# Expert items of a two-layer transformer tower: where TensorE transposes the next item's rows

## The chip, the cores and the metric

The kernel runs on one core of one Trainium2 chip. The metric is the device time of one execution in microseconds (us); smaller is better. The engines of the core run beside each other, each through its own list of instructions in order, and meet only at semaphores: TensorE (PE) multiplies and transposes and writes to the accumulators in PSUM, ScalarE (ACT) and VectorE (DVE) work on tiles, GpSimd (POOL) issues gathers by index, and SyncE (SP) issues the plain transfers.

## The reference, cut to what matters

The tower makes a token state from a small state-space formula and sends it through two blocks, each with attention and a feed-forward part, with a layer norm after every residual sum. The change lies in the feed-forward part of the second block, a mixture of experts over 4096 tokens (16 sequences of 256) of 512 features:

```python
h = _rmsnorm(x, rms_weight)
ht = h.reshape(-1, d)
probs = jax.nn.softmax(ht @ router_w, axis=-1)
topv, topi = jax.lax.top_k(probs, K)          # K = 2 of 8 experts
...
g = jnp.einsum('td,edf->tef', ht, w_gate)
u = jnp.einsum('td,edf->tef', ht, w_up)
eo = jnp.einsum('tef,efd->ted', jax.nn.silu(g) * u, w_down)
moe = jnp.einsum('te,ted->td', w_dense, eo)
sh = jax.nn.silu(ht @ sw_gate) * (ht @ sw_up) @ sw_down
return (moe + sh).reshape(b, s, d)
```

Each expert, and the shared one, takes 512 features to 256 (gate and up) and back to 512 (down).

## The kernel before

The stages follow one another: the token state and the attention and feed-forward part of the first block, the attention of the second, then the router, which computes for every token its two experts and writes token lists; then the **expert items**; and at the end the combination of the experts' outputs with the last layer norm. The items take about a fifth of the time and are the only stage that the change touches.

An item is 512 rows (`CHUNK`, four tiles of 128 rows, `ROWS`) against the weights of one expert. There are 31: 8 shared items (all tokens against the shared expert, rows from `e_res`) and 23 slots (rows of one expert, gathered by index from memory). All products are made of three single ones, high by high, high by low and low by high part (`mm3`, L430 to L432), so each operand is split: ACT writes the high part, and DVE the rest. An item's steps, with the lines that do them:

- **norm** (DVE L2102 for shared items, L2232 for slots): four instructions that scale the rows in `e_xin`. For a slot the rows come by a gather (POOL L2064 and L2068), which waits until the item before has been transposed, since `e_xin` exists once; ACT sums their squares (L2009), and POOL takes the power (L2082, L2084).
- **inputs**: PE transposes the four tiles of `e_xin` (L1933, four transposes of 128x128 for a tile) into two PSUM tiles, `e_tp0` and `e_tp1`, in turn. ACT copies each out as the high part `e_xTh` (L2001), DVE subtracts to get the low part `e_xTl` (L2199) and so frees the PSUM tile (semaphore `e_x_lo`). Tiles 2 and 3 must wait for the release of tiles 0 and 1.
- **gu** (gate and up), once for each half f of the 256 columns: PE makes 12 products for gate and 12 for up. ACT applies silu to gate (L2017), DVE multiplies by up (L2205, semaphore `e_mul_done`), ACT copies the high part `e_aTh` (L2021), DVE makes the low part `e_aTl` (L2208).
- **down**: PE makes 24 products into `e_dn` (L430 to L432), DVE takes them out (L2219 for shared items, L2216 for slots).
- **weights** of the next slot: ACT and DVE split them (L2028, L2225).

The items overlap. `item_segments` (from L1703) writes the same order of steps on all engines: in segment n it calls norm of item n+1, gu of item n with f=0, inputs of item n+1, down of item n-1, weights of item n+1, the squares of item n+2, and gu of item n with f=1. Each engine has a handler for the steps in which it takes part and skips the others. So the order on ACT around the change is: silu for f=0, the copy L2021 for f=0 (which waits for `e_mul_done`), then the four copies L2001; and on DVE: norm of the next item, L2205, L2208, then the four subtractions L2199. These orders are fixed when the program is built.

Of the kernel before, what the change touches and what calls it, by code (L numbers as in the profile page):

```python
# [16 lines left out]
CD = D // P  # L17
# [35 lines left out]
def carry_wait(eng, passed):  # L53


    eng.sem_inc(passed, 1)  # L56
# [371 lines left out]
def mm3(pe, out, lhs, rhs, start, stop):  # L428

    pe.matmul(out, lhs[0], rhs[0], start=start, stop=False)  # L430
    pe.matmul(out, lhs[0], rhs[1], start=False, stop=False)  # L431
    return pe.matmul(out, lhs[1], rhs[0], start=False, stop=stop)  # L432
# [1200 lines left out]
ROWS = 4  # L1633
# [69 lines left out]
def item_segments(eng, h):  # L1703

    def call(name, *args):
        if name in h:
            h[name](*args)  # L1710

    def segment(n, parity, slots):

        before, this, after, next_but_one = slots
        it = Item(n, this, parity)
        if after is not None:
            call("norm", Item(n + 1, after, 1 - parity))
        call("gu", it, 0)
        if after is not None:
            call("inputs", Item(n + 1, after, 1 - parity))  # L1720
        if before is not None:
            call("down", Item(n - 1, before, 1 - parity))
        if after:
            call("weights", Item(n + 1, True, 1 - parity))
        if next_but_one:
            call("squares", Item(n + 2, True, parity))
        call("gu", it, 1)

    def fixed(n):
        segment(n, n % 2, [None if not 0 <= k < ITEMS else k >= SHARED for k in range(n - 1, n + 3)])  # L1730

    call("weights", Item(0, False, 0))
    call("norm", Item(0, False, 0))
    call("inputs", Item(0, False, 0))
    fixed(0)
    fixed(1)
    with eng.Fori(0, (SHARED - 4) // 2) as i:
        segment(i * 2 + 2, 0, [False] * 4)
        segment(i * 2 + 3, 1, [False] * 4)
    for n in range(SHARED - 2, SHARED + 2):  # L1740
        fixed(n)
    pairs = (SLOTS - 4) // 2
    with eng.Fori(0, pairs) as i:
        segment(i * 2 + (SHARED + 2), 0, [True] * 4)
        segment(i * 2 + (SHARED + 3), 1, [True] * 4)
    for n in range(SHARED + 2 + 2 * pairs, ITEMS):
        fixed(n)
    call("down", Item(ITEMS - 1, True, (ITEMS - 1) % 2))


def expert_items(nc, m, res, place, share, w_in, rms_in, router_in, tri_in, small_in, tok_in, ident_in, h3,
# [12 lines left out]
    xT = [[m.sb(f"e_xT{p}{n}", [P, CD, CHUNK], F32R) for p in "hl"] for n in range(2)]  # L1764
# [4 lines left out]
    wb = [[m.sb(f"e_w{p}{n}", [P, WCOLS], F32R) for p in "hl"] for n in range(2)]  # L1769
# [19 lines left out]
    gu = [m.ps(f"e_gu{n}", [P, CHUNK]) for n in range(4)]  # L1789
# [36 lines left out]
    gu_ready = m.sem("e_gu_ready")  # L1826
    silu_done = m.sem("e_silu_done")
    mul_done = m.sem("e_mul_done")
# [16 lines left out]
    def down_w(w, f):  # L1845
        return w[:, 2 * CD * F + f * D:2 * CD * F + (f + 1) * D]

    @block.sync
    def _(sp):
        for dst, src in ((ident[:, :], ident_in), (rms[:, :], rms_in), (rraw[:, :, :], router_in),  # L1850
                         (tri[:, :, :], tri_in), (small[:, :], small_in), (tok[:, :], tok_in)):
            sp.dma_start(dst, src).then_inc(consts, 16)
        h3_v = h3.rearrange("b (t p) d -> p (b t) d", p=P)

        def load_res(k, par):
            sp.dma_start(res[:, bass.ds(k * ROWS, ROWS), :], h3_v[:, bass.ds(k * ROWS, ROWS), :])\
              .then_inc(res_landed[par], 16)

        load_res(0, 0)
        load_res(1, 1)  # L1860
        sp.dma_start(wraw[:, :], w_in[E]).then_inc(raw_landed, 16)
        with sp.Fori(0, SHARED // 2 - 1) as i:
            for par in range(2):

                sp.wait_ge(ss_done, i * 2 + (par + 1))
                load_res(i * 2 + (par + 2), par)

        def load_w(j, s):
            sp.wait_ge(w_lo, j * 3)
            e = sp.value_load(owner[0:1, bass.ds(s, 1)], min_val=0, max_val=E - 1)  # L1870
            sp.dma_start(wraw[:, :], w_in[bass.ds(e, 1)].rearrange("o p n -> (o p) n")).then_inc(raw_landed, 16)

        def after_down(it):
            if it.slot:
                sp.wait_ge(d_used, it.n * 4 + 6)
                s = it.n - SHARED
                sp.dma_start(ys[bass.ds(s, 1)].rearrange("o p r d -> (o p) r d"), yb[:, :, :]).then_inc(y_stored, 16)

        def after_weights(it):
            if isinstance(it.n, int) and (it.n == 0 or it.n == ITEMS - 1):  # L1880
                if it.n == 0:
                    sp.wait_ge(rt_done, 1)
                    load_w(1, 0)
                return
            load_w(it.j + 1, it.n + 1 - SHARED)

        item_segments(sp, {"down": after_down, "weights": after_weights})
        sp.wait_ge(y_stored, 16 * SLOTS)

    @block.tensor  # L1890
    def _(pe):
        pe.sem_inc(c_t, 2)
        pe.wait_ge(consts, 96)
        pe.wait_ge(r_prep, 2)
        pe.sem_inc(c_lg, 1)

        def tiles(ch):
            pe.wait_ge(c_normed, ch.k + 1)
            for t in range(ROWS):
                pe.wait_ge(c_lo, ch.k * ROWS + (t + 1))  # L1900
                for c in range(CD):
                    mm = pe.transpose(tp[t % 2][:, c * P:(c + 1) * P], xc[ch.parity][:, t, c * P:(c + 1) * P],
                                      ident[:, :])
                mm.then_inc(c_t, 1)

        def logits(ch):
            pe.wait_ge(c_lo, ch.k * ROWS + (ROWS + 2))
            pe.wait_ge(lt_read, ch.k + 1)
            for c in range(CD):
                mm = mm3(pe, dn[0][0:E, :], [x[:, c, :] for x in router], [x[:, c, :] for x in xT[ch.parity]],  # L1910
                         c == 0, c == CD - 1)
            mm.then_inc(c_lt, 1)

        def turned(ch):
            pe.wait_ge(lt_read, ch.k + 2)
            pe.wait_ge(c_lgd, ch.k + 1)
            carry_wait(pe, pe_passed)
            for t in range(ROWS):
                mm = pe.transpose(dn[1][:, t * E:(t + 1) * E], lt[:, t * P:(t + 1) * P], ident[0:E, 0:E])
            mm.then_inc(c_lg, 1)  # L1920

        chunk_steps(pe, {"tiles": tiles, "logits": logits, "turned": turned})
        pe.wait_ge(rt_mm, 1)
        flat = mm_[:, :, :].rearrange("p t e -> p (t e)")
        pe.matmul(dn[0][:, 0:TT * E], tri[:, 0, :], flat, start=True, stop=True)
        pe.matmul(dn[1][:, 0:TT * E], tri[:, 1, :], flat, start=True, stop=True).then_inc(rt_pe, 1)

        def inputs(it):
            pe.wait_ge(x_normed, it.n + 1)
            for t in range(ROWS):  # L1930
                pe.wait_ge(x_lo, it.n * 4 + (t + 1))
                for c in range(CD):
                    mm = pe.transpose(tp[t % 2][:, c * P:(c + 1) * P], xin[:, t, c * P:(c + 1) * P], ident[:, :])  # L1933
                mm.then_inc(t_ready, 1)

        def gate_up(it, f):
            if f == 0:
                pe.wait_ge(x_lo, it.n * 4 + 6)
                pe.wait_ge(w_lo, it.j * 3 + 2)
            pe.wait_ge(mul_done, it.n * 2 + (f + 1))  # L1940
            x, w = xT[it.parity], wb[it.wbuf]
            for k, part in enumerate((gate, up)):
                for c in range(CD):
                    mm = mm3(pe, gu[2 * f + k][:, :], [part(y, c, f) for y in w], [y[:, c, :] for y in x], c == 0,
                             c == CD - 1)
                mm.then_inc(gu_ready, 1)

        def down(it):
            pe.wait_ge(a_lo, it.n * 2 + 2)
            pe.wait_ge(w_lo, it.j * 3 + 3)  # L1950
            a, w = aT[it.parity], wb[it.wbuf]
            for t in range(ROWS):
                pe.wait_ge(d_used, it.n * 4 + (t + 1))
                for f in range(CF):
                    mm = mm3(pe, dn[t % 2][:, :], [y[:, f, t * P:(t + 1) * P] for y in a], [down_w(y, f) for y in w],
                             f == 0, f == CF - 1)
                mm.then_inc(d_ready, 1)

        pe.wait_ge(rt_done, 1)
        item_segments(pe, {"inputs": inputs, "gu": gate_up, "down": down})  # L1960

    @block.scalar
    def _(act):
# [511 lines left out]
```

## Time and profile before

| | |
|---|---|
| median of three executions | 3661.39 us (3650.56 to 3669.72) |
| the profiled execution | 3656.74 us |
| its span, first to last instruction | 3654.9 us |
| TensorE busy, share of the span | 82% |
| VectorE, ScalarE, GpSimd busy | 71%, 43%, 26% |
| mean granted TensorE clock | 0.932 of full speed |
| first product of the first item, last of the last | 2846.5 us, 3505.7 us |

The profile is one execution: times in it are microseconds from the first instruction. A row of the timeline shows an instruction or several like it in a row, when it started and how long it took, and in square brackets how long its engine had been idle before and what ended that. Matmuls are pipelined: one of 512 columns is shown with 0.39 us, but the next starts 0.23 us after it.

### The profile page before, as it was taken

The numbers are of one execution on the slowest core, as the hardware profiler recorded it, in microseconds if no ns is written. First come the engines' busy times: TensorE is split into PE (matmuls) and PEld (weight loads), VectorE is DVE, ScalarE is ACT, GpSimd is POOL, SyncE is SP. The second block draws the span as 40 slices with busy tenths as digits, with TensorE's granted clock in tenths as the row PEclk, the third lists the DMA queues.
The fourth block names the chain that finished last, engine by engine and source line by source line (L and its number), as shares of the span: only waits on it lengthen the run. The fifth ranks groups of instructions, "written<-read, shape, count | busy, mean of one in ns | idle before, by whom it ended". The sixth has DMA issues, their size and how long they took to land. (4 is left out here: it accounts for less than half of the span.)

```text
span 3654.9 us, 60625 instructions
## 1 busy us (share of the span) xinstructions
PE 3000.4 (82%) x18910; PEld 2602.3 (71%) x18926; DVE 2592.2 (71%) x6815; ACT 1574.5 (43%) x4548; POOL 960.2 (26%) x1195
## 2 busy tenths in 40 slices
PE   4768999999999999999679888888965788898830
PEld 4767888888888888888657777777743677777720
DVE  9976777777777777777657777777745556666635
ACT  5533343443443443444345555555543234444412
POOL 0003333333333333333222122222210712222235
PEclk9999999999999999999879989899977999999965
DMA  2220000000000000000100000000021014554535
GB/s 85 75 98 21 18 18 17 17 17 17 17 17 17 17 17 17 9 15 13 56 12 24 12 24 23 12 23 23 17 82 46 18 41 156 176 176 164 161 125 185
DMA packets 121354, 190.34 MB, mean 52 GB/s; under 512 B 74865, under 2 KB 77554, under 8 KB 115090
## 3 DMA queue, kind: packets, MB, share of 16 engines
q1 hardware_dynamic: 106642, 147.96, 12.2%
q0 software_dynamic: 14592, 41.04, 4.1%
q8 instruction: 43, 0.70, 0.1%
q14 instruction: 77, 0.63, 0.1%
HBM read 131.22 MB, written 57.75 MB: 52 GB/s over the span
## 5 line engine op out<-in xcount | busy, mean ns | idle before, releaser
L834 POOL TENSOR_TENSOR turn<-turn 128x256 f32<-128x256 f32 x272 | 200.7, 738 | 791.4 <-DVE turn L899 791.4
L430 PE MATMUL proj<-xTh,wqh 128*128 128x256 f32 x1024 | 298.9, 292 | 0.0
L431 PE MATMUL proj<-xTl,wqh 128*128 128x256 f32 x1024 | 289.6, 283 | 0.0
L432 PE MATMUL proj<-xTh,wql 128*128 128x256 f32 x1024 | 289.5, 283 | 0.0
L430 PE MATMUL acc<-woh,oTh 128*128 128x512 f32 x512 | 228.4, 446 | 65.9 <-DVE oTl L974 61.9
L965 DVE CUSTOM_DVE_ANT_0 prob<-sc,mask 128x128 f32<-128x128 f32 (+1 forms) x512 | 162.7, 355 | 152.6 <-PE sc L432 151.0
L984 DVE TENSOR_SCALAR prob<-prob,inv 128x128 f32<-128x128 f32 (+1 forms) x512 | 253.7, 535 | 9.1
L796 ACT ACTIVATE oTh<-oTp 128x256 fp32r<-128x256 f32 x256 | 98.4, 384 | 366.3 <-PE oTp L432 366.3
L1410 ACT ACTIVATE b_prob<-b_prob,b_mx 128x128 f32<-128x128 f32 (+1 forms) x512 | 227.0, 447 | 50.9 <-DVE b_mx L1588 50.1
L801 ACT ACTIVATE prob<-prob,mx 128x128 f32<-128x128 f32 (+1 forms) x512 | 226.6, 446 | 50.9 <-DVE mx L965 50.8
L839 POOL TENSOR_TENSOR ql<-turn,qh 128x256 fp32r<-128x256 f32 x240 | 177.1, 738 | 135.0 <-ACT qh L772 135.0
L1339 PE MATMUL b_oTp<-b_pTh,b_vh 128*128 128x256 f32 (+1 forms) x512 | 164.7, 322 | 55.5 <-DVE b_pTl L1595 54.9
L420 PE MATMUL kps<-vv,s 128*128 128x64 f32 x512 | 136.2, 422 | 87.8 <-DVE s L296 46.4
L432 PE MATMUL acc<-woh,oTl 128*128 128x512 f32 x512 | 205.8, 402 | 0.0
L431 PE MATMUL acc<-wol,oTh 128*128 128x512 f32 x512 | 204.6, 400 | 0.0
L431 PEld LDWEIGHTS proj<-xTl,wqh 128*128 128x128 f32 x1024 | 196.3, 192 | 0.6
L430 PEld LDWEIGHTS proj<-xTh,wqh 128*128 128x128 f32 x1024 | 196.1, 191 | 0.6
L432 PEld LDWEIGHTS proj<-xTh,wql 128*128 128x128 f32 x1024 | 195.6, 191 | 0.0
L430 PE MATMUL e_gu<-e_xTh,e_wh 128*128 128x512 f32 x496 | 193.1, 389 | 1.5 <-DVE e_xTl L2199 1.5
L431 PE MATMUL e_gu<-e_xTl,e_wh 128*128 128x512 f32 x496 | 193.0, 389 | 0.0
L432 PE MATMUL e_gu<-e_xTh,e_wl 128*128 128x512 f32 x496 | 193.0, 389 | 0.0
L420 PEld LDWEIGHTS kps<-vv,s 128*128 128x128 f32 x512 | 123.9, 332 | 89.8 <-issue 89.8
(375 smaller groups left out, 10060.3 us busy)
## 6 DMA issues: line engine op xcount, KB each, us to landing
e_wraw<-in_wexp SPq DMA_DIRECT2D x24, 1536.0 KB, 6.6
ys<-e_yb SPq DMA_DIRECT2D x23, 1024.0 KB, 5.4
h<-kout SPq DMA_DIRECT2D x16, 512.0 KB, 3.9
xs<-h SPq DMA_DIRECT2D x32, 256.0 KB, 3.0
res<-h SPq DMA_DIRECT2D x32, 256.0 KB, 3.7
h<-res SPq DMA_DIRECT2D x16, 512.0 KB, 2.8
b_x<-h SPq DMA_DIRECT2D x16, 512.0 KB, 4.0
h<-b_y SPq DMA_DIRECT2D x16, 512.0 KB, 3.0
```

The source lines that it names most:

```text
L420: mm = pe.matmul(kps[chunk % 4][:, h, :], s1[chunk % S_BUFS][:, h], vv[n % 2][:, j * HC + h, :], start=True, stop=one)
L430: pe.matmul(out, lhs[0], rhs[0], start=start, stop=False)
L431: pe.matmul(out, lhs[0], rhs[1], start=False, stop=False)
L432: return pe.matmul(out, lhs[1], rhs[0], start=False, stop=stop)
L796: act.activation(oT[0][:, :], oTp[:, 0:S], ACT.Copy).then_inc(ot_hi, 1)
L801: ins = act.activation(prob[h % 2][:, a:b], prob[h % 2][:, a:b], ACT.Exp, bias=mx[:, h % 2, t:t + 1], scale=-1.0, accum_out=sums[:, h % 2, ...
L834: pool.tensor_tensor(a, a, b, ALU.add).then_inc(rope_sum, 1)
L839: pool.tensor_tensor(lo, products(r)[0], hi.bitcast(F32), ALU.subtract).then_inc(rope_lo, 1)
L965: ins = dve.tensor_tensor_reduce(out=prob[h % 2][:, a:b], in0=sc[:, a:b], in1=mask[:, 2 * P - (b - a):2 * P], scale=-SCALE, scalar=BIG, op ...
L984: ins = dve.tensor_scalar(prob[h % 2][:, a:b], prob[h % 2][:, a:b], inv[:, h % 2, t:t + 1], None, ALU.mult)
L1339: mm = pe.matmul(o[:, first:S], v[seg.parity][a][:, t, cols], p[b][:, keys], start=r == 0 and t == 0 and n == 0, stop=r == 3 and t == 1 an ...
L1410: ins = act.activation(prob[s % 4][:, a:b], prob[s % 4][:, a:b], ACT.Exp, bias=mx[:, s % 4, t:t + 1], scale=-1.0, accum_out=sums[:, seg.pa ...
```

## The change

Nothing is computed differently. The handler `inputs` of PE becomes `input_pair`, which transposes two tiles instead of four, and its handler `gu` becomes `gu_part`, which makes either gate or up. `item_segments` calls them in turn: gate, tiles 0 and 1 of the next item, up, tiles 2 and 3, and then down as before. The other engines have no handlers of the new names and keep `gu` and `inputs` where they were. The number of instructions that work is the same on every engine.

```diff
         if after is not None:
             call("norm", Item(n + 1, after, 1 - parity))
+        for part in range(2):
+            call("gu_part", it, 0, part)
+            if after is not None:
+                call("input_pair", Item(n + 1, after, 1 - parity), part)
         call("gu", it, 0)
         if after is not None:
             call("inputs", Item(n + 1, after, 1 - parity))
...
+        for part in range(2):
+            call("gu_part", it, 1, part)
         call("gu", it, 1)
...
-        def inputs(it):
+        def input_pair(it, part):
             pe.wait_ge(x_normed, it.n + 1)
-            for t in range(ROWS):
+            for t in range(2 * part, 2 * part + 2):
                 pe.wait_ge(x_lo, it.n * 4 + (t + 1))
                 for c in range(CD):
                     mm = pe.transpose(tp[t % 2][:, c * P:(c + 1) * P], xin[:, t, c * P:(c + 1) * P], ident[:, :])
                 mm.then_inc(t_ready, 1)
 
-        def gate_up(it, f):
-            if f == 0:
+        def gate_or_up(it, f, k):
+            if f == 0 and k == 0:
                 pe.wait_ge(x_lo, it.n * 4 + 6)
                 pe.wait_ge(w_lo, it.j * 3 + 2)
-            pe.wait_ge(mul_done, it.n * 2 + (f + 1))
-            x, w = xT[it.parity], wb[it.wbuf]
-            for k, part in enumerate((gate, up)):
-                for c in range(CD):
...
+            if k == 0:
+                pe.wait_ge(mul_done, it.n * 2 + (f + 1))
+            x, w, part = xT[it.parity], wb[it.wbuf], (gate, up)[k]
...
-        item_segments(pe, {"inputs": inputs, "gu": gate_up, "down": down})
+        item_segments(pe, {"input_pair": input_pair, "gu_part": gate_or_up, "down": down})
```

On PE, around the products with f=0 of one segment: `e_gu0` is gate, `e_gu1` up, `e_tp0` and `e_tp1` are the two PSUM tiles of the transposes, `e_dn0` begins down. Before:

```order
L432 MATMUL e_gu0<-e_xTh1,e_wl0 128x512
L430 MATMUL e_gu1<-e_xTh1,e_wh0 128x512
...
L432 MATMUL e_gu1<-e_xTh1,e_wl0 128x512
L1933 MATMUL e_tp0<-e_ident,e_xin 128x128 x4
L1933 MATMUL e_tp1<-e_ident,e_xin 128x128 x4
L1933 MATMUL e_tp0<-e_ident,e_xin 128x128 x4
L1933 MATMUL e_tp1<-e_ident,e_xin 128x128 x4
L430 MATMUL e_dn0<-e_wh0,e_aTh0 128x512
```

And the same place in the changed kernel:

```order
L432 MATMUL e_gu0<-e_xTh1,e_wl0 128x512
L1941 MATMUL e_tp0<-e_ident,e_xin 128x128 x4
L1941 MATMUL e_tp1<-e_ident,e_xin 128x128 x4
L430 MATMUL e_gu1<-e_xTh1,e_wh0 128x512
...
L432 MATMUL e_gu1<-e_xTh1,e_wl0 128x512
L1941 MATMUL e_tp0<-e_ident,e_xin 128x128 x4
L1941 MATMUL e_tp1<-e_ident,e_xin 128x128 x4
L430 MATMUL e_dn0<-e_wh0,e_aTh0 128x512
```

The first two tiles, with their wait for `e_x_normed`, moved ahead of the 12 up products; the other two stay between up and down.

On ACT, the steps that empty these tiles, with the semaphores that each waits for, in the kernel before:

```order
L2017 ACTIVATE e_sg<-e_gu 128x512 [waits e_a_lo,e_gu_ready]
L2021 ACTIVATE e_aTh<-e_sg 128x512 [waits e_d_ready,e_mul_done]
L2001 ACTIVATE e_xTh<-e_tp 128x4x128 [waits e_gu_ready,e_t_ready]
L2001 ACTIVATE e_xTh<-e_tp 128x4x128 [waits e_t_ready] x3
L2028 ACTIVATE e_wh<-e_wraw 128x1024 [waits e_d_ready,e_raw_landed]
```

And in the changed kernel:

```order
L2025 ACTIVATE e_sg<-e_gu 128x512 [waits e_a_lo,e_gu_ready]
L2029 ACTIVATE e_aTh<-e_sg 128x512 [waits e_d_ready,e_mul_done]
L2009 ACTIVATE e_xTh<-e_tp 128x4x128 [waits e_gu_ready,e_t_ready]
L2009 ACTIVATE e_xTh<-e_tp 128x4x128 [waits e_t_ready] x3
L2036 ACTIVATE e_wh<-e_wraw 128x1024 [waits e_d_ready,e_raw_landed]
```

Nothing moved there but the line numbers: the first copy out of a transposed tile still stands behind the copy that waits for `e_mul_done`. DVE, POOL and SP have the same order before and after as well.

## Rows read from the trace of the kernel before

**Rows 1.** Stretches: us, busy PE, PEld, DVE, ACT, POOL; granted clock, DMA share, GB/s:
```profile
2900.00:2920.00 20.00, 18.03 (x88) 14.79 (x87) 10.65 (x16) 4.63 (x8) 15.16 (x16) 1.00 0.02 1
3100.00:3120.00 20.00, 18.33 (x87) 14.72 (x85) 12.73 (x18) 9.37 (x19) 5.34 (x7) 1.00 0.55 184
```

**Rows 2.** Waits in the slots, 2980 to 3480 us: total, times, longest:
```profile
DVE e_sg L2205 <- ACT e_sg L2017: 55.6, 23, 5.7
PE e_tp L1933 <- DVE e_xTl L2199: 34.6, 23, 1.7
PE e_tp L1933 <- DVE e_xin L2232: 20.5, 19, 2.0
```

**Rows 3.** Timeline of segment 1 (shared item), and norm and L2205 of segment 6:
```profile
2863.96 2.73 DVE L2102 SCALAR_TENSOR_TENSOR e_xin<-e_res,e_scale,e_rms 128x512 f32<-128x512 f32 x4
...
2864.19 0.39 PE L432 MATMUL e_gu<-e_xTh,e_wl 128*128 128x512 f32 x1
2864.42 0.39 PE L430 MATMUL e_gu<-e_xTh,e_wh 128*128 128x512 f32 x1
...
2867.41 0.69 DVE L2205 TENSOR_TENSOR e_sg<-e_sg,e_gu 128x512 f32<-128x512 f32 x1 [0.71 <-PE e_gu L432]
...
2868.67 1.07 ACT L2001 ACTIVATE e_xTh<-e_tp 128x512 fp32r<-128x512 f32 x2
...
2870.14 1.25 PE L1933 MATMUL e_tp<-e_ident,e_xin 128*128 128x128 f32 x8 [1.96 <-DVE e_xTl L2199]
...
2871.15 0.48 PE L430 MATMUL e_dn<-e_wh,e_aTh 128*128 128x512 f32 x1
...
2966.27 2.73 DVE L2102 SCALAR_TENSOR_TENSOR e_xin<-e_res,e_scale,e_rms 128x512 f32<-128x512 f32 x4
2969.72 0.69 DVE L2205 TENSOR_TENSOR e_sg<-e_sg,e_gu 128x512 f32<-128x512 f32 x1 [0.71 <-PE e_gu L432]
```

**Rows 4.** Timeline of slots: the first, one in the middle, the last:
```profile
2987.61 2.74 DVE L2232 SCALAR_TENSOR_TENSOR e_xin<-e_xin,e_ss,e_rms 128x512 f32<-128x512 f32 x4
2990.26 0.68 DVE L2205 TENSOR_TENSOR e_sg<-e_sg,e_gu 128x512 f32<-128x512 f32 x1
...
3114.13 0.39 PE L432 MATMUL e_gu<-e_xTh,e_wl 128*128 128x512 f32 x1
...
3115.59 2.73 DVE L2232 SCALAR_TENSOR_TENSOR e_xin<-e_xin,e_ss,e_rms 128x512 f32<-128x512 f32 x4
...
3118.24 0.68 DVE L2205 TENSOR_TENSOR e_sg<-e_sg,e_gu 128x512 f32<-128x512 f32 x1
3118.46 1.09 PE L1933 MATMUL e_tp<-e_ident,e_xin 128*128 128x128 f32 x8 [1.22 <-DVE e_xin L2232]
...
3461.07 2.73 DVE L2232 SCALAR_TENSOR_TENSOR e_xin<-e_xin,e_ss,e_rms 128x512 f32<-128x512 f32 x4
3463.72 0.68 DVE L2205 TENSOR_TENSOR e_sg<-e_sg,e_gu 128x512 f32<-128x512 f32 x1
...
3466.44 1.97 PE L1933 MATMUL e_tp<-e_ident,e_xin 128*128 128x128 f32 x8 [1.50 <-DVE e_xTl L2199]
...
3468.06 0.78 PE L430 MATMUL e_dn<-e_wh,e_aTh 128*128 128x512 f32 x1
```

**Rows 5.** Stretches: one in the router stage, two of 20 us in the slots:
```profile
2798.00:2799.50 1.50, 1.50 (x8) 1.12 (x7) 0.55 (x1) 0.92 (x2) 0.00 (x0) 0.50 0.00 0
...
3040.00:3060.00 20.00, 17.32 (x78) 14.21 (x77) 12.78 (x17) 9.92 (x19) 3.65 (x6) 0.91 0.51 176
...
3460.00:3480.00 20.00, 16.49 (x75) 13.55 (x74) 13.63 (x19) 7.15 (x11) 0.08 (x1) 0.91 0.24 100
```

**Rows 6.** PE's timeline in the router stage:
```profile
2766.48 1.97 PE L1902 MATMUL e_tp<-e_ident,e_yb 128*128 128x128 f32 x8 [4.24 <-DVE e_xTl L2117]
...
2797.17 1.97 PE L1902 MATMUL e_tp<-e_ident,e_xin 128*128 128x128 f32 x8 [3.51 <-DVE e_xTl L2117]
...
2800.20 0.39 PE L430 MATMUL e_dn<-e_xTh,e_routerh 128*8 128x512 f32 x1
```

More of the change, by code:

```diff
@@ L1733, in item_segments @@
     call("norm", Item(0, False, 0))
+    for part in range(2):
+        call("input_pair", Item(0, False, 0), part)
     call("inputs", Item(0, False, 0))
@@ L1934, in inputs @@
                 mm.then_inc(t_ready, 1)
-        def gate_up(it, f):
-            if f == 0:
+        def gate_or_up(it, f, k):
+            if f == 0 and k == 0:
                 pe.wait_ge(x_lo, it.n * 4 + 6)
                 pe.wait_ge(w_lo, it.j * 3 + 2)
-            pe.wait_ge(mul_done, it.n * 2 + (f + 1))
-            x, w = xT[it.parity], wb[it.wbuf]
-            for k, part in enumerate((gate, up)):
-                for c in range(CD):
-                    mm = mm3(pe, gu[2 * f + k][:, :], [part(y, c, f) for y in w], [y[:, c, :] for y in x], c == 0,
-                             c == CD - 1)
-                mm.then_inc(gu_ready, 1)
+            if k == 0:
+                pe.wait_ge(mul_done, it.n * 2 + (f + 1))
+            x, w, part = xT[it.parity], wb[it.wbuf], (gate, up)[k]
+            for c in range(CD):
+                mm = mm3(pe, gu[2 * f + k][:, :], [part(y, c, f) for y in w], [y[:, c, :] for y in x], c == 0,
+                         c == CD - 1)
+            mm.then_inc(gu_ready, 1)
         def down(it):
```

## The prediction, made before the changed kernel ran

> **What bounds the kernel now.** I read the stretches of 20 us first. In the expert items PE is busy 18 us of 20, at full clock, DVE 11 to 13 and ACT 5 to 9 [rows 1]: here the path to the end runs through PE, or through what PE waits for. The waits show where. In the slots PE waits before its transposes for two things: 23 times for `e_xTl`, that is for DVE to release a PSUM tile, 34.6 us in all, and 19 times for `e_xin`, that is for norm, 20.5 us in all [rows 2]. Then I read one segment of either kind step by step, because the change moves one of these waits across other work.
>
> In a shared segment [rows 3] up begins at 2864.42 (gate's last product starts at 2864.19, products follow one another every 0.23 us). DVE's L2205, which needs up whole, starts at 2867.41, 2.99 us after up began. Behind it ACT makes its high part, and only then, at 2868.67, does ACT begin to empty tiles 0 and 1, though PE had transposed them right after up. DVE subtracts, and tile 2 starts at 2870.14, after an idle 1.96 us: 2.73 us after L2205, whatever the transposes did. The last eight transposes take 1.01 us, and down starts at 2871.15. The reader is to see that the chain to tile 2 starts with **up's end**, not with the transposes of tiles 0 and 1; these lie hidden beside it. And norm, which DVE begins at 2863.96, ends 2.73 us later, at 2866.69: well after gate is through, but before up is. Up hides it.
>
> In a slot the norm comes later still. In the middle one [rows 4] gate's last product starts at 3114.13 and ends at 3114.52; norm runs from 3115.59 to 3118.32; L2205 starts at 3118.24, with no idle time before it, since DVE goes to it straight from norm. So up had been through for a while, and DVE's order, norm first, sets the pace. The first and the last slot look the same: L2205 starts 0.09 and 0.08 us before norm's recorded end [rows 4]. Of the 23 slots 19 do so; four start 0.15 to 0.17 us after it, which I neglect (0.9 us in all).
>
> **The change part by part.** *It removes and adds no work.* PE makes the same 16 transposes and 24 products; the handlers of ACT, DVE, POOL and SP, and their DMAs, keep their order. What moves is one wait and eight transposes.
>
> *Tiles 2 and 3.* That their wait for tiles 0 and 1 would now be hidden by up is what the new place looks like, but the row says no: ACT's copy of tile 0 stands behind the copy that waits for `e_mul_done`, which DVE gives only after up. So the wait of 2.73 us after L2205 stays as it is: gain 0. What is lost is that tiles 0 and 1 are no longer made inside it.
>
> *Tiles 0 and 1, and the new wait.* Their wait for norm now stands ahead of up. On PE's queue up, tiles 2 and 3, down and everything later are behind it; L2205 on DVE and the copies on ACT wait for up, and in a slot POOL's gather for the next item waits for tile 3. The time from norm's end to L2205 becomes: 0.14 us until the transposes start (3118.32 to 3118.46 [rows 4]), 1.01 us for eight of them (the last eight of [rows 3]), 2.99 us from up's first product to L2205 [rows 3]: **4.14 us**.
> - Shared, segments 1 to 6: 2866.69 + 4.14 = 2870.83 instead of 2867.41, that is +3.42; in the last of them 2969.00 + 4.14 against 2969.72, the same [rows 3]. 6 x 3.42 = 20.5 us.
> - Slots, 23 segments: 4.14 + 0.08 = 4.22 us each; 97.1 us.
> - Segment 0: its norm is not behind another item's gu, so I count only the transposes, 1.0 us (0 and 3.42 are the bounds).
>
> Does anything take this back? After tile 3 all goes as before: down, gu with f=1 and the next gate on PE without a break, and the gather, the squares and the power that lead to the next norm. In a shared segment PE is what next reaches the norm; in a slot it is the gather's chain, which starts with tile 3 too. Nothing on either starts earlier than before, so each delay stays. The sum is 118.6 us for 30 segments.
>
> *The clock.* PE now stands idle in a slot from 3114.52 to 3118.46, 3.94 us in the middle one, then transposes. Before, the stretch without products held 1.22 us idle, 1.09 us of transposes and 1.5 us idle [rows 4], and the clock fell to 1.2 of 2.4 GHz in seven of the 23, always at tile 2: stretches of 20 us with a mean of 0.91, the first and the last of them in [rows 5]. There it slowed tiles 2 and 3, 1.62 instead of 1.01 us in the last slot [rows 4], so +0.61; the products behind had slack. The nearest row for the new wait is the router's, idle 3.51 to 4.24 us, four times, with the transposes after it at low clock each time [rows 5, 6]: from 2797.17 the eight transposes and three products took 3.03 us, against 1.01 + 3 x 0.23 = 1.70, so 1.33 us, now on the path. How often? Between the seven of 23 of these slots and each time, as in the router; I take 12, a bit under halfway, since the router repeats one rhythm and the slots don't. 12 x 1.33 - 7 x 0.61 = +11.7 us. Bounds: none, -4.3; all 23, +26.3; and if all 12 up products stayed at low clock (3.03 - 1.62 is 0.47 each), 23 x (0.61 + 12 x 0.24) - 4.3 = +76.
>
> A rule of the Trainium skill speaks against the change here: "TensorE: Matmul & The Clock Gate", section "HAM oscillation", describes a loop in which each round waits for data and TensorE begins every round at half rate, so that the price is paid per round. By that rule the term would be its bound of 23 falls rather than 12; the slots of this trace, with seven falls in 23 rounds, agree with it only in part.
>
> **The sum.** The profiled execution took 3656.74 us; + 118.6 + 11.7 = **3787 us**. That execution lies 4.7 us under the median of the three shown, and the three lie 19 us apart, so this is within their spread; I leave it out of the sum and put it into the range.
>
> **The rivals.**
> 1. *The wait for tile 2 goes under up* (the other side). If ACT emptied tiles 0 and 1 while PE makes up, tile 2 would find its PSUM tile free, and PE would lose 34.6 us less in the slots [rows 2] and 1.96 us less in each of seven shared segments [rows 3]: -48 us, 3608 us. It decides by whether ACT's first copy starts before up's last product. For it: the transposes are early enough. Against it: the copy's place on ACT behind a wait for DVE's L2205, and norm, which comes only after gate.
> 2. *Norm is in time.* If DVE reached norm early enough, only the eight transposes would be added ahead of up: 30 x 1.01, 3687 us. It decides at norm's end before gate's end; the trace has it 2.3 us (shared) and 3.8 us (slot) after [rows 3, 4]. DVE could only be earlier if L2205 and L2208 of the item before were, and these are fed by PE.
> 3. *The clock falls in each slot.* As in the router, at 1.33 us each: 3656.7 + 118.6 + 26.3 = 3802 us, up to 3851 us where all of up is slow. For it: a longer idle than any in the items before. Against it: seven of 23 before, with nearly as long a stretch without products. By the Trainium skill's page named above this would be the outcome.
> 4. *The clock hardly falls*: 3656.7 + 118.6 - 4.3 = 3771 us. For it: now two shorter stretches without products instead of one.
>
> **How the numbers follow.** The forecast (both delays, 5 to 17 falls, 3775 to 3797 us) 0.66; rival 3 0.15; rival 4 0.10; rival 1 0.04; rival 2 0.04; no change, since something I don't see takes the delay back, 0.01. The predicted time is 3787 us. The range goes from rival 4 less the spread of executions, 3758, to half the way into rival 3 and the same spread, 3822; outside lie rivals 1 and 2 and a third of rival 3, some 0.14. A measurement of this kernel tells about 0.5%, 18 us, from no change. Faster by more: rival 1, 0.04. Within: 0.01. Slower by more: all else, 0.95.
>
> **What would show it.** In the changed kernel's waits, PE before its transposes for `e_xin` 29 or 30 times, some 2.4 us in shared segments and 3.9 us in slots; L2205 (now L2213) about 4.1 us after norm's end; tile 2 still 2.7 us after it, with PE idle some 2.8 us there; the segments 20.5 us apart now at 23.9, the slots 4.2 us longer. The forecast is wrong if ACT's copies of tile 0 start before up ends, if norm ends before gate, or if the gather's chain from tile 3 to norm gets shorter. A miss of the clock alone shows as low granted clock in up, in more or fewer slots than 12.

## The result, and the profile after

| | before | after |
|---|---|---|
| median of the runs beside each other | 3663.84 us (4) | 3825.34 us (3814.72 to 3832.45, 4) |
| ratio, 95% interval | | 1.0444 (1.0404 to 1.0484) |
| profiled execution | 3656.74 us | 3820.70 us |
| mean granted TensorE clock | 0.932 | 0.920 |

The change costs 4.4%. The forecast was 3787 us; the median lies 38 us above it and 3 us above the range. The profiled execution took 164 us more than that of before, where the steps of the prediction add up to 130. The rows below answer to those of before. Lines after the change stand eight later: L1941 are the transposes, L2213 is the multiplication by up, L2110 and L2240 are the norm. First the page's span and busy times, of the changed kernel:

```profile
span 3818.9 us, 60634 instructions
PE 3054.3 (80%) x18910; PEld 2641.0 (69%) x18926; DVE 2593.6 (68%) x6815; ACT 1573.9 (41%) x4548; POOL 958.2 (25%) x1195
```

DVE, ACT and POOL do what they did before. Only PE's busy time grew, with the same instructions: some of them ran longer. Next the waits of the slots, 3010 to 3640 us (total, times, longest), which answer to [rows 2]:

```profile
DVE e_sg L2213 <- PE e_gu L432: 128.1, 23, 6.9
PE e_tp L1941 <- DVE e_xin L2240: 81.7, 23, 4.5
PE e_tp L1941 <- DVE e_xTl L2207: 65.8, 23, 2.9
```

PE now waits for norm in each of the 23 slots (3.55 us on average; before it was 0.9, in 19 of them), and still for a tile's release, 2.86 us where it was 1.5. New is the first row: DVE, which used to reach the multiplication late, now stands idle in front of it, 5.6 us a slot, until up is through. Then a shared segment of the changed kernel, as in [rows 3] (start, length, engine, line, operation; idle before):

```profile
2895.17 2.73 DVE L2110 SCALAR_TENSOR_TENSOR e_xin<-e_res,e_scale,e_rms 128x512 f32<-128x512 f32 x4
2895.40 0.39 PE L432 MATMUL e_gu<-e_xTh,e_wl 128*128 128x512 f32 x1
...
2898.05 1.09 PE L1941 MATMUL e_tp<-e_ident,e_xin 128*128 128x128 f32 x8 [2.26 <-DVE e_xin L2110]
...
2898.89 0.48 PE L430 MATMUL e_gu<-e_xTh,e_wh 128*128 128x512 f32 x1
...
2901.93 0.69 DVE L2213 TENSOR_TENSOR e_sg<-e_sg,e_gu 128x512 f32<-128x512 f32 x1 [4.03 <-PE e_gu L432]
...
2903.26 1.06 ACT L2009 ACTIVATE e_xTh<-e_tp 128x512 fp32r<-128x512 f32 x2
...
2904.80 1.25 PE L1941 MATMUL e_tp<-e_ident,e_xin 128*128 128x128 f32 x8 [2.91 <-DVE e_xTl L2207]
...
2905.82 0.48 PE L430 MATMUL e_dn<-e_wh,e_aTh 128*128 128x512 f32 x1
...
2925.84 0.69 DVE L2213 TENSOR_TENSOR e_sg<-e_sg,e_gu 128x512 f32<-128x512 f32 x1 [4.09 <-PE e_gu L432]
```

Gate is through, PE is idle 2.26 us for norm, makes two tiles, then up, and DVE multiplies 4.03 us after norm's end at 2897.90. ACT empties tile 0 only at 2903.26, 5.2 us after PE began it, since it stands behind the copy that waits for `e_mul_done`; so PE stands idle a second time, 2.91 us. The next multiplication comes 23.91 us later, 20.5 before.

Last a slot of the changed kernel, as in [rows 4], and then stretches of it (columns as in [rows 1]; the first number after POOL is the granted clock):

```profile
3153.59 2.73 DVE L2240 SCALAR_TENSOR_TENSOR e_xin<-e_xin,e_ss,e_rms 128x512 f32<-128x512 f32 x4
...
3156.46 1.97 PE L1941 MATMUL e_tp<-e_ident,e_xin 128*128 128x128 f32 x8 [3.91 <-DVE e_xin L2240]
...
3158.08 0.78 PE L430 MATMUL e_gu<-e_xTh,e_wh 128*128 128x512 f32 x1
...
3161.93 0.69 DVE L2213 TENSOR_TENSOR e_sg<-e_sg,e_gu 128x512 f32<-128x512 f32 x1 [5.62 <-PE e_gu L432]
...
3164.74 1.25 PE L1941 MATMUL e_tp<-e_ident,e_xin 128*128 128x128 f32 x8 [2.85 <-DVE e_xTl L2207]
```

```profile
2898.00:2901.90 3.90, 3.84 (x20) 3.00 (x20) 0.00 (x0) 0.00 (x0) 2.94 (x4) 1.00 0.03 5
3156.40:3158.08 1.68, 1.62 (x8) 1.62 (x9) 0.00 (x0) 0.00 (x0) 0.00 (x0) 0.50 0.00 0
3158.08:3160.00 1.92, 1.92 (x7) 1.58 (x6) 0.00 (x0) 0.00 (x0) 0.00 (x0) 0.55 0.00 0
3160.00:3161.90 1.90, 1.90 (x9) 1.20 (x7) 0.00 (x0) 0.00 (x0) 0.00 (x0) 1.00 0.00 0
3180.00:3200.00 20.00, 14.11 (x50) 11.48 (x51) 8.83 (x14) 3.13 (x6) 4.10 (x5) 0.74 0.25 86
```

In the shared segment above, the same twenty instructions run at full clock. In the slot, after an idle of 3.91 us, the transposes run at 1.2 of 2.4 GHz, so do the first products of up, and the multiplication comes 5.61 us after norm's end instead of 4.1. From the first transpose to up's last product it takes 3.45 us at full clock and 4.8 to 5.1 after a fall. So it goes in 22 of the 23 slots (behind idles of 2.65 to 4.54 us; in one of these it takes 6.3 us) and in two of six shared segments (behind 2.2 to 2.3 us). The one slot that kept full clock had an idle of 2.85 us, longer than in seven that did not. In the 20-us stretch the clock is 0.74; the lowest quoted of before is 0.91 [rows 5]. Over all the slots it is 0.90, and 0.98 before.

**Where the 164 us came from**, by the differences of the two timelines: norm's end to the multiplication, 23.1 us in shared segments 1 to 6 and 129.0 in the slots, together 152.1; segment 0 up to its multiplication, 4.5; from down to the next norm's end, 8.2; tiles 2 and 3, 0.7; the rest of the program, -1.5.

### The profile page after: what moved, and what is told of

It is laid out like the page before. It is cut to its first block and busy times, and to the rows that moved or that the text cites. A ratio compares the mean times of both kernels' runs of the same rounds, so it can differ in the third digit from the quotient of the medians.

```text
span 3818.9 us, 60634 instructions
## 1 busy us (share of the span) xinstructions
PE 3054.3 (80%) x18910; PEld 2641.0 (69%) x18926; DVE 2593.6 (68%) x6815; ACT 1573.9 (41%) x4548; POOL 958.2 (25%) x1195
## 3 DMA queue, kind: packets, MB, share of 16 engines
q1 hardware_dynamic: 106642, 147.96, 11.7%
## 5 line engine op out<-in xcount | busy, mean ns | idle before, releaser
L1941 PE MATMUL e_tp<-e_ident,e_xin 128*128 128x128 f32 x496 | 94.5, 347 | 197.2 <-DVE e_xTl L2207 86.7
L1941 PEld LDWEIGHTS e_tp<-e_ident,e_xin 128*128 128x128 f32 x496 | 71.6, 175 | 226.6 <-issue 125.5
L2213 DVE TENSOR_TENSOR e_sg<-e_sg,e_gu 128x512 f32<-128x512 f32 x62 | 42.6, 688 | 253.3 <-PE e_gu L432 199.3
L430 PE MATMUL e_gu<-e_xTh,e_wh 128*128 128x512 f32 x496 | 209.8, 423 | 1.4 <-DVE e_xTl L2207 1.4
L431 PE MATMUL e_gu<-e_xTl,e_wh 128*128 128x512 f32 x496 | 203.4, 410 | 0.0
L432 PE MATMUL e_gu<-e_xTh,e_wl 128*128 128x512 f32 x496 | 202.2, 408 | 0.0
```

## The experiments

Two questions: which part of the price belongs to which cause (handlers, transposes, norm, ACT's order, clock), and whether the place is bad in itself or for what stands beside it. Ratios are against the kernel before.

**1. Divided handlers, old order.**

```diff
         for part in range(2):
             call("gu_part", it, 0, part)
+        for part in range(2):
             if after is not None:
                 call("input_pair", Item(n + 1, after, 1 - parity), part)
```

> The changed kernel with both pairs of transposes put back behind up; the divided handlers stay. My theory: all of the loss comes from the first pair's place ahead of up, so this runs as the kernel before, 3664 us, within 15 us. Rival: the divided handlers themselves (more register and semaphore instructions on PE) cost something; then it stays above 3700 us.

Measured: 3660.0 us, ratio 1.0008 (0.9992 to 1.0024). Its waits in the slots are those of [rows 2]:

```profile
PE e_tp L1942 <- DVE e_xTl L2208: 35.2, 23, 1.9
PE e_tp L1942 <- DVE e_xin L2241: 19.9, 19, 2.6
```

The division costs nothing that shows beyond the interval; the 4.4% are the place.

**2. The first pair does not wait for norm.** It transposes a constant tile, so the first two tiles of each item are left out.

```diff
-            pe.wait_ge(x_normed, it.n + 1)
+            if part == 1:
+                pe.wait_ge(x_normed, it.n + 1)
...
+                    src = xin[:, t, c * P:(c + 1) * P] if part else tri[:, 0, :]
```

> The changed kernel's order, but the first pair transposes a constant (tri), not the item's rows, and so does not wait for norm; the second pair still does. This leaves the first two tiles of each item out of the computation. My theory: without norm's wait ahead of up the stall goes, up costs only the 0.85 us of the eight transposes in the shared segments and nothing in the slots, where norm sets the pace anyhow: 3655 to 3680 us, the clock falling in about a third of the slots as before. Rival: the transposes between two runs of products cost by their place (TensorE changes from products to transposes and back, PSUM); then it stays near 3800 us.

Measured: 3681.51 us, ratio 1.0067 (1.0042 to 1.0092). A shared segment of this kernel:

```profile
2905.74 2.74 DVE L2112 SCALAR_TENSOR_TENSOR e_xin<-e_res,e_scale,e_rms 128x512 f32<-128x512 f32 x4
...
2906.27 1.03 PE L1943 MATMUL e_tp<-e_ident,e_tri 128*128 128x128 f32 x8
...
2910.18 0.69 DVE L2215 TENSOR_TENSOR e_sg<-e_sg,e_gu 128x512 f32<-128x512 f32 x1 [1.70 <-PE e_gu L432]
```

PE goes from gate to the pair to up without a break, and the multiplication is 1.57 to 1.71 us behind norm in the six shared segments instead of 0.64 to 0.79: the pair alone costs 0.92 us there, and on average 0.66 in the slots, where I had expected norm to hide it. So without the wait for norm 0.67 of the change's 4.44% are left, some 25 of its 161 us. In the trace 21 us lie between norm's end and the multiplication; in three shared segments the way from down to the next norm is 1.6 us longer as well, at low clock. The rest of the 161 us comes with the wait for norm and what that does to the clock.

**3. ACT and DVE empty tiles 0 and 1 first.** The changed order on PE, with the copies and subtractions of tiles 0 and 1 ahead of the copy that waits for `e_mul_done`, and ahead of the multiplication.

```diff
         call("gu", it, 0)
+        call("silu", it, 0)
         if after is not None:
+            call("empty", Item(n + 1, after, 1 - parity), 0)
+        call("gu_rest", it, 0)
+        if after is not None:
+            call("empty", Item(n + 1, after, 1 - parity), 1)
             call("inputs", Item(n + 1, after, 1 - parity))
```

> The changed kernel's order on PE, and on ACT and DVE the first two tiles are emptied right after silu of gate, ahead of the copy that waits for up and of the product with up. My theory: tile 2's wait of 2.8 us stayed only because of ACT's and DVE's order; here it goes under up, and with it 3 us per shared segment and 3.8 us per slot: about 3716 us (3694 if the clock also stays up, 3732 at the worst). The stall before up stays, so it is still slower than the kernel before. Rival: tile 2 waits for something else; then 3820 us as the changed kernel.

Measured: 3712.95 us, ratio 1.0158 (1.0127 to 1.0189). A slot of it, and one stretch of that slot:

```profile
3139.30 2.73 DVE L2252 SCALAR_TENSOR_TENSOR e_xin<-e_xin,e_ss,e_rms 128x512 f32<-128x512 f32 x4
...
3142.17 1.76 PE L1950 MATMUL e_tp<-e_ident,e_xin 128*128 128x128 f32 x8 [2.81 <-DVE e_xin L2252]
3143.20 0.60 ACT L2018 ACTIVATE e_xTh<-e_tp 128x512 fp32r<-128x512 f32 x1 [3.12 <-PE e_tp L1950]
...
3147.49 1.03 PE L1950 MATMUL e_tp<-e_ident,e_xin 128*128 128x128 f32 x8
3147.75 0.69 DVE L2225 TENSOR_TENSOR e_sg<-e_sg,e_gu 128x512 f32<-128x512 f32 x1 [2.46 <-PE e_gu L432]
```

```profile
3142.10:3148.30 6.20, 6.13 (x29) 5.29 (x29) 1.93 (x3) 1.19 (x2) 0.00 (x0) 0.72 0.02 8
```

ACT empties tile 0 while up runs, and tile 2 follows up with no idle. From the multiplication to down the 29 segments from segment 1 on take 15.9 us together, where the changed kernel takes 113.7 and the kernel before 113.0. That the wait for tile 2 stayed in the changed kernel was therefore ACT's and DVE's order, as the prediction had it. But the idle in front of the pair is still there, the clock still falls behind it (0.72 over pair, up and tiles 2 and 3), and the kernel is still slower than before.

**4. Throwaway products in the stall.** PE makes products into up's accumulator, 9 in a shared item and 15 in a slot, between gate and the first pair. Up's first product overwrites them; only PE is busy instead of idle.

```diff
+            if f == 0 and k == 0:
+                for i in range(15 if it.slot else 9):
+                    pe.matmul(gu[1][:, :], up(w[0], i % CD, 0), x[0][:, i % CD, :], start=True, stop=True)
```

> The changed kernel with idle TensorE time filled: behind gate, 9 more products (15 in the slots) into the accumulator of up, which up clears; they fit into the stall of 2.2 us (2.7 to 4.5 us). Their results are thrown away. My theory: 1.5 us of the 5.6 us between norm's end and the product with up in each slot is the low clock after the stall; with TensorE busy in it the clock stays up and this falls to 4.1 us: 3783 us (3790 if it still falls in some). Rival: the excess over 4.1 us is not the clock's, and the time stays at 3820 us or grows.

Measured: 3788.26 us, ratio 1.035 (1.0328 to 1.0372). The pair and up of a slot, PE's rows and the clock:

```profile
3232.91 3.56 PE L1957 MATMUL e_gu<-e_xTh,e_wh 128*128 128x512 f32 x15
3237.48 1.09 PE L1941 MATMUL e_tp<-e_ident,e_xin 128*128 128x128 f32 x8 [1.00 <-DVE e_xin L2243]
```

```profile
3237.40:3241.50 4.10, 3.84 (x20) 3.00 (x20) 0.07 (x1) 0.00 (x0) 0.00 (x0) 1.00 0.00 0
```

There are 417 products more, and the kernel is **faster** than the changed one: 1.035 against 1.0444, which is 34 us (17 either way). Norm, the pair and up stand as they did; the multiplication comes 4.0 to 4.1 us after norm where the products fit, 4.4 to 4.6 in twelve slots where fifteen overran the stall, and nowhere 5.6. From norm's end to the multiplication the 29 segments take 122.6 us instead of 155.5. So the price of the clock is at least 33 us here, and the delay without it is the 4.14 us of the prediction. The item stage as a whole is 27 us shorter in the trace (795.7 us against 823.0): its last item, which has no stall to fill, pays for its fifteen products, and its first gate ran 2 us longer at low clock.

**5. Norm in halves.** Norm signals after its second of four instructions, and the first pair waits for that.

```diff
-            pe.wait_ge(x_normed, it.n + 1)
+            pe.wait_ge((x_half, x_normed)[part], it.n + 1)
...
+                    if t == 1:
+                        ins.then_inc(x_half, 1)
```

> The changed kernel, with norm reporting its first two tiles by a semaphore of their own after two of its four instructions; the first pair waits for that. My theory: the stall before up is the wait for norm's end, so it shrinks by the two later instructions, 1.37 us in each of 30 segments: 41 us less than the changed kernel if the clock falls as often (3784 us), down to 3750 us if it falls no more. Rival: the stall is set by something else than norm; then 3825 us as the changed kernel.

Measured: 3750.12 us, ratio 1.0259 (1.0229 to 1.0289). A slot and the clock over its pair and up:

```profile
3159.32 2.73 DVE L2243 SCALAR_TENSOR_TENSOR e_xin<-e_xin,e_ss,e_rms 128x512 f32<-128x512 f32 x4
...
3160.86 1.09 PE L1942 MATMUL e_tp<-e_ident,e_xin 128*128 128x128 f32 x8 [2.37 <-DVE e_xin L2243]
...
3164.82 0.69 DVE L2216 TENSOR_TENSOR e_sg<-e_sg,e_gu 128x512 f32<-128x512 f32 x1 [2.77 <-PE e_gu L432]
```

```profile
3160.60:3164.90 4.30, 3.85 (x20) 3.00 (x20) 1.53 (x4) 0.00 (x0) 0.00 (x0) 1.00 0.14 57
```

Signalling 1.37 us earlier in 29 segments is 40 us. From norm's end to the multiplication they take 82.3 us instead of 155.5, 73 less: behind the shorter idles, 0.85 to 3.0 us, the clock fell ahead of up in two of 29 segments only, behind 2.9 and 3.0 us. The 33 us beyond the earlier signal are what the fourth experiment found, by another way. Two things go with it. The low clock did not vanish but moved to where it costs less: tiles 2 and 3 are slow in 17 of 30 segments, against eight in the changed kernel, and from the multiplication to down it takes 117.5 us instead of 113.7. And the length of the idle alone does not decide: nine idles of 2.02 to 2.79 us were followed by full clock here, while in the changed kernel seven of eight slots with idles of 2.65 to 2.85 us fell.

**6 and 7. The old order with ACT's and DVE's copies first**, since the third experiment says that their order is what tile 2 waits for. Then the same with norm in halves as well (the diffs are those of experiments 3 and 5, on the kernel before).

> The kernel before (all four tiles behind up), with ACT and DVE emptying the first two tiles ahead of their work on gate and up of f=0. My theory: tile 2's wait in the kernel before is ACT's and DVE's order, not PE's; emptied first, tile 2 can start some 2.0 us after norm's end instead of 2.65 in the slots and 1.1 us sooner after up in the shared segments: 23 x 0.65 + 7 x 1.1 = 23 us less than the kernel before, ratio 0.994. Rival: the product with up, now later on DVE, or down's wait for its low part takes its place; then no gain or a loss.

> The same, and norm reporting its first two tiles by themselves. My theory: in the slots tile 0 is transposed and copied while norm does its last two tiles, so tile 2 starts some 0.7 us after norm's end instead of 2.65 and the gather for the next item 1.75 us sooner; the shared segments as in the run before: some 48 us less than the kernel before, ratio 0.987. Rival: TensorE or the copies of the weights pace the slots then, and less than half of it is seen, ratio above 0.993.

Measured: 3632.36 us, ratio 0.993 (0.9911 to 0.9948), and 3628.67 us, ratio 0.9918 (0.9896 to 0.994). A slot of the sixth:

```profile
3108.79 2.73 DVE L2244 SCALAR_TENSOR_TENSOR e_xin<-e_xin,e_ss,e_rms 128x512 f32<-128x512 f32 x4
...
3111.66 1.09 PE L1942 MATMUL e_tp<-e_ident,e_xin 128*128 128x128 f32 x8
...
3113.80 1.25 PE L1942 MATMUL e_tp<-e_ident,e_xin 128*128 128x128 f32 x8 [1.06 <-DVE e_xTl L2211]
...
3118.18 0.50 PE L430 MATMUL e_dn<-e_wh,e_aTh 128*128 128x512 f32 x1 [0.36 <-DVE e_yb L2228]
```

The idle before tile 2 is 1.06 us (1.5 before), tile 2 comes 2.28 us after norm's end, and both kernels are beaten without moving anything on PE. A part is given back by a new small wait: the subtraction and the multiplication push back DVE's copies of down, and PE waits 0.36 us for one here, 7.9 us in 20 slots together. Halving norm brought some 4 us more by the medians, with intervals that overlap, and 10 us in the item stage of the two profiled executions; some 25 were expected. In the seventh's slots ACT's weight copies, which wait for down, are followed at once by the squares for the next norm:

```profile
3105.07 2.96 ACT L2042 ACTIVATE e_wh<-e_wraw 128x1024 fp32r<-128x1024 f32 x3 [4.72 <-PE e_dn L432]
...
3107.93 0.62 ACT L2021 ACTIVATE e_aTh<-e_xin 128x512 fp32r<-128x512 f32 x1
```

So it is in 13 of 22 slots (at most 0.05 us of idle), in the sixth kernel as in the seventh, and in four in the kernel before; in the others ACT waits for the gather between the two. So in more than half of the slots norm seems to hang on ACT rather than on the gather; that is read from the traces and was not tried.

**8. The changed place with both obstacles gone**: copies first and norm in halves.

> The changed kernel's order on TensorE with both of its obstacles taken away: ScalarE and VectorE empty tiles 0 and 1 ahead of the copy that waits for e_mul_done and of the multiplication, and norm signals after its second of four instructions, for which the first pair of tiles waits. The same two edits on the old order gave 3628.7 us, so this tells whether the changed place is worth anything by itself once nothing stands in its way. By the steps that stood in the traces: from down's start to norm's end 16.0 us (shared) and 17.5 us (slots); then 1.37 us earlier (half of norm) + 0.14 until the pair + 0.85 for it + 12 x 0.227 = 2.73 for up + 1.0 for tiles 2 and 3: a segment of 19.4 us (shared) and 20.9 us (slots), against 20.2 and 20.3 us in the old order with the same two edits. So -0.8 x 6 + 0.6 x 23: about 9 us above it, 3638 us (3628 to 3648), ratio about 0.995: the place gains in the shared items, where TensorE paces, and loses in the slots, where the norm does. Rival, the clock: if the idle time ahead of the first pair, still some 2 us in a slot, leaves up at low clock as in the changed kernel, 1.0 to 1.5 us more in most slots: 3660 to 3675 us, ratio 1.0 to 1.005.

Measured: 3638.16 us, ratio 0.9946 (0.9927 to 0.9964). A slot:

```profile
3110.77 2.73 DVE L2255 SCALAR_TENSOR_TENSOR e_xin<-e_xin,e_ss,e_rms 128x512 f32<-128x512 f32 x4
...
3112.31 1.09 PE L1951 MATMUL e_tp<-e_ident,e_xin 128*128 128x128 f32 x8 [1.49 <-DVE e_xin L2255]
...
3116.00 1.03 PE L1951 MATMUL e_tp<-e_ident,e_xin 128*128 128x128 f32 x8
...
3116.79 0.48 PE L430 MATMUL e_dn<-e_wh,e_aTh 128*128 128x512 f32 x1
```

One stall is left, 1.49 us, and tiles 2 and 3 follow up directly. The total is as expected, though made up otherwise: segments of 20.0 us (shared) and 21.1 (slots) where 19.4 and 20.9 were forecast, against 20.2 in either kind in the seventh; and the clock fell ahead of up in four slots. The place is not bad in itself. It needs norm early and ACT's copies first, and even then it is no better than the old place with the same help: 3638 us against 3629, with intervals of the ratio that overlap.

## Why the prediction was wrong, step by step

- **Tile 2's wait stays: gain 0.** Held. Tile 2 came 2.73 to 2.87 us after the multiplication, as before, and the third experiment shows that ACT's and DVE's order is the reason: with the copies first the wait is gone.
- **Norm's end to the multiplication, 4.14 us.** Held wherever the clock did: 4.01 to 4.10 us in five segments, made of 0.15 + 0.84 + 3.04 in the one shown, where I had 0.14 + 1.01 + 2.99. The fourth experiment shows it for the slots.
- **Segment 0, +1.0 us.** It became 4.5, but little of that is the change's. The item stage began 1.4 us later in that execution, and the first gate ran at a granted clock of 0.51 where it had 1.00 before, 2.2 us longer; in the first experiment, with the old order, it ran at 0.53 too. PE went from gate to the pair without idle there, so norm delayed nothing, and the transposes cost 0.9 us: this term held.
- **Nothing gives the delay back.** Held; but I also took it that nothing gets longer. From down to the next norm's end the 30 segments took 8.2 us more, 2.0 of it in one shared segment and 1.4 in segment 0, both right behind slow transposes of tiles 2 and 3. Where the other 4.8 come from stays open.
- **The clock, +11.7 us: the step that failed.** I put 12 falls at 1.33 us and took off seven at 0.61 that would no longer happen. The trace has 22 falls in the slots and two in shared segments, where I had counted none, each some 1.5 us beyond the 4.14; what norm's end to the multiplication took beyond the forecast is 34.5 us. And the credit did not come: tiles 2 and 3 were slow in six slots of the changed kernel, in seven before (26.4 us from tile 2 to down in the slots, 27.1 before), while the idle ahead of them grew, from 1.5 us to 2.86 on average. Together 34 instead of 11.7, so 23 of the 34 us that the profiled execution lies above the sum. The number of falls is the larger part of it: 12 more at the forecast's own 1.33 us are 16 us. The experiments put the same price on it: 33 us when the stall was filled, 33 when it was shortened.
- **What in the working went wrong:** the rows that I had were the router's, where such an idle was followed by low clock four times of four, and seven of 23 slots, where a shorter idle was. The new idle, 3.55 us on average, was of the router's kind, and I averaged the two instead of taking the row that it resembled. "The router repeats one rhythm and the slots don't" was an argument without a row.
- **The rivals.** The third, a fall in each slot (3802 to 3851 us), is what happened; it had 0.15. The first, tile 2 hidden under up, comes true only when ACT's order is changed too (third experiment). The second, norm in time, was imitated by the second experiment: 3681.51 us, where it gave 3687. The fourth, hardly any falls, 3771, is near the fourth experiment's 3788.
- **Slips in the working.** The upper end of the range, 3822 us, does not follow from its words: half the way from 3802 to 3851 is 3826 before a spread is added. The chances outside the range add up to 0.13, not 0.14. And in the shared segment norm ends 2.1 us behind gate's last product; the 2.3 of the second rival counts from up's start.

The rule that spoke against the change came out in the slots: the Trainium skill, "TensorE: Matmul & The Clock Gate", section "HAM oscillation", describes a loop in which the wait of each round is long enough that TensorE starts every round at half rate. By it the term is its bound of 23 falls; the changed kernel's trace agrees in the slots, with 22 of 23 at low clock behind the wait, and at 1.5 us a fall where the bound had 1.33. In the shared segments, which wait 2.2 us, two of six were at low clock.

## What to carry to other kernels

Work that is ready late should not be put ahead of work that is ready early on an engine that runs in order: the wait comes along, and everything behind it pays. Before splitting a pair of hand-offs, look at where the engine on the other side has its half of it; here the order of ScalarE and VectorE, and not TensorE's, held the tile, and changing that alone won 0.7%. And where a change lengthens TensorE's idle time inside a loop, take the price of its clock from the row whose idle is as long, in every round, rather than a share of rounds. In the changed kernel that would have been right for all 15 idles of 3.45 us and more; shorter ones went either way.

## What the hardware showed that was not expected

- A fall cost nearly the same wherever it showed: 3.45 us from the first transpose to up's last product at full clock, 4.8 to 5.1 in 23 of 24 falls of the changed kernel (6.3 in the other), whether the eight transposes took 1.09 us or 1.97. What the transposes were spared, the products paid.
- Useless products made the kernel faster: 417 products more (19327 against 18910 matmul records) and the ratio fell from 1.0444 to 1.035.
- Behind an idle of 2.2 us the clock fell in two of six shared segments of the changed kernel, and in three of six with the copies first: within one kernel the same code, an idle within 0.1 us, and either outcome.
